# One array for x, the contexts and the first three weights, and four last loads in halves

## The chip, the cores and the metric

The kernel runs on all 8 cores of one Trainium2 chip, each with its own share of the batches and no exchange between them. The metric is device time in microseconds of the slowest core; lower is better. Every core has TensorE (PE in the profile), VectorE (DVE), ScalarE (ACT), GpSimd (POOL), and SyncE (SP), which here only issues DMAs. 16 DMA engines per core move data between HBM and the on-chip memory (SBUF).

## The reference

Three layers act on x of shape 32 x 32 x 256. `ctx` is 32 x 257 x 256.

```python
x = x + xattn(layernorm(x), ctx, ctx, mask, ...)   # 16 heads, 32 queries, 257 keys
x = x + attn(layernorm(x), ...)                    # 16 heads, rotary positions, causal over 32
x = x + ffn(layernorm(x), gate_w, w1, w2)          # 8 experts

# in ffn, C = 256, H = 1024, E = 8, cap = 8 of the 32 tokens of a batch
probs = softmax(x @ gate_w)
top_p, top_idx = top_k(probs over tokens, cap)     # each expert picks 8 tokens of each batch
h = gelu(x[top_idx] @ w1[e])
y = (h @ w2[e]) * top_p
out = zeros.at[top_idx].add(y)
```

## The kernel before, in words

A core takes 4 batches, so x is one tile of 128 rows (4 batches x 32 tokens) by 256. The order of the instructions on every engine is written out by hand, in one function `perceiver`, with a block for each engine and semaphores between them (`d_x`, `d_ctx`, `d_w2` and the like count landed DMAs; a wait is `wait_ge`).

**Loads.** All data comes in by DMAs from two queues, each in the order of its code. SP's (from L317): x, wq, wk, context 1, the constants, contexts 2 and 3, `late` (the weights of the second layer and others, 1544 KB), `bo`, seven of the eight w1 matrices and `w2[3]`, without any wait. Then come three waits on TensorE and GpSimd, because the destinations are memory that earlier data holds: `w2[0]` and `w2[1]` after the last scores (L338), `w1[7]` and `w2[2]` (L342, L343), and `w2[4]` to `w2[7]` (L348) once the last context values are computed. ScalarE's queue: the early constants, the mask, context 0 (L726), wv (L727). A w1 or w2 matrix is 1024 KB, 8192 bytes in each of the 128 partitions.

In memory, before the change, x, wq, wk, wv and the contexts are arrays of their own; the part of one that a DMA takes is one unbroken block, with a row for each partition behind the other: 1024 bytes a row for x, 2048 for the weights, 2064 for a context (two halves of 258 words). The source of a DMA is named by its array (`in_x`, `in_ctx`); in the profile all w1 and w2 loads are `w<-in_w`.

**The first layer.** VectorE normalises x (L894 to L911; GpSimd computes the deviation in between, L839, L841), TensorE turns it (L423), multiplies by wq (L367, `tb<-xT,wq`), then computes the keys of batch 0 from context 0 and wk (L367, `kvb<-ctxT,wk`). For batches 1 to 3 contexts and weights are split into a high and a low part, and a product takes three passes. Of context 1 VectorE makes both parts (L924, L926). GpSimd makes the low parts of wk and wv (L844), and both of context 2. TensorE needs the low part of context 1 at `kvb<-ctxL,wkH`.

**The last layer.** Experts are taken four at a time, as four blocks of 32 columns. `hidden(g, n)` (L647) computes hidden values, `turn_hidden` turns them, and `result(g, half)` multiplies them with w2: 64 matmuls (L666) for a group g, eight slices k of w2 by four experts. Half 0 takes k = 0 to 3, half 1 takes k = 4 to 7. At k = 0 each expert's matmul waits for its w2 matrix. Group 1 (experts 4 to 7) writes `scores` and is followed by the last sums (L694, L698), the copies and the store.

Of the kernel before, what the change touches and what calls it, by code (L numbers as in the profile page):

```python
# [22 lines left out]
BATCHES, S, D = 32, 32, 256  # L23
B = BATCHES // CORES
KEYS = 257
KP = KEYS + 1
H, DK = 16, 16
E, CAP, HID = 8, 8, 1024
EPS = 1e-5
NEG = -10000.0  # L30
P = 128
C = D // P
# [4 lines left out]
HC = HID // P  # L37
EG = NQ
# [68 lines left out]
def perceiver(nc, a, out):  # L107
    with ExitStack() as ctx:
# [6 lines left out]
        def sem(name):  # L115
            return ctx.enter_context(nc.semaphore(name))
# [32 lines left out]
        w2 = [laid(f"w2_{e}", e * HC * D, [HC, D]) for e in range(EG)]  # L149
# [3 lines left out]
        at = 3 * C * B * KP  # L153
# [6 lines left out]
        wq, wk, wv = (laid(n, k * C * D, [C, D]) for k, n in enumerate(("wq", "wk", "wv")))  # L160
        at = 3 * C * D
# [55 lines left out]
            sem(n) for n in ("d_x", "d_early", "d_cst", "d_wk", "d_wq", "d_wv", "d_late", "d_bo", "d_mask", "d_out"))  # L217
        d_ctx = [sem(f"d_ctx{b}") for b in range(B)]
        d_w1, d_w2 = ([sem(f"d_w{n}_{e}") for e in range(E)] for n in (1, 2))

        bc = [(b, c) for b in range(B) for c in range(C)]
        name = "{}{}".format
# [94 lines left out]
        @block.sync  # L317
        def _(sp):
            sp.dma_start(x_sb[:], a["x"]).then_inc(d_x, 16)
            sp.dma_start(wq[:], a["wq"]).then_inc(d_wq, 16)  # L320
            sp.dma_start(wk[:], a["wk"]).then_inc(d_wk, 16)

            def load_context(b):
                sp.dma_start(ctxT[:, b], a["ctx"][b]).then_inc(d_ctx[b], 16)

            load_context(1)
            sp.dma_start(cst[:, EARLY:], a["consts"][:, EARLY:]).then_inc(d_cst, 16)
            for b in range(2, B):
                load_context(b)
            sp.dma_start(late[:], a["late"]).then_inc(d_late, 16)  # L330
            sp.dma_start(bo[:], a["bo"]).then_inc(d_bo, 16)
            for e in range(E - 1):
                sp.dma_start(w1[e], a["w1"][e]).then_inc(d_w1[e], 16)
            sp.dma_start(w2[EG - 1], a["w2"][EG - 1]).then_inc(d_w2[EG - 1], 16)

            sp.wait_ge(*pe_s("s15"))
            for e in range(2):
                sp.dma_start(w2[e], a["w2"][e]).then_inc(d_w2[e], 16)  # L338

            sp.wait_ge(*pe_o("o3"))  # L340
            sp.wait_ge(*pool_r("p31"))
            sp.dma_start(w1[E - 1], a["w1"][E - 1]).then_inc(d_w1[E - 1], 16)  # L342
            sp.dma_start(w2[2], a["w2"][2]).then_inc(d_w2[2], 16)  # L343

            sp.wait_ge(*pe_v("v3"))
            sp.wait_ge(*pe_c("vlast"))
            for e in range(EG, E):
                sp.dma_start(w2[e], a["w2"][e]).then_inc(d_w2[e], 16)  # L348
            sp.wait_ge(*dve_y("f0"))
            sp.wait_ge(*act_y("f1"))  # L350
            sp.dma_start(out, fin).then_inc(d_out, 16)
            sp.wait_ge(d_out, 16)

        @block.tensor
        def _(pe):
# [303 lines left out]
            def result(g, half):  # L659
                pe.wait_ge(*(act_ht if half == 0 else dve_ht)(f"t{g}"))  # L660
                for k in range(half * HC // 2, (half + 1) * HC // 2):
                    for j in range(EG):
                        e = g * EG + j
                        if k == 0:
                            pe.wait_ge(d_w2[e], 16)
                        m = mm(y_bank[g][Q * j:Q * (j + 1), 0:D], hidT[g][:, k, Q * j:Q * (j + 1)], w2[e][:, k],  # L666
                               start=(k == 0), stop=(k == HC - 1))
                if half:
                    m.then_inc(pe_y.sem, 1)
# [12 lines left out]
            turn_hidden(0)  # L682
            hidden(1, 1)
            result(0, 0)
            result(0, 1)
            turn_hidden(1)

            pe.wait_ge(*dve_y("y0"))
            for n in range(2):
                mm(out_bank[n][:, 0:P], selT[:, 0], ys[:, 0, n * P:(n + 1) * P], start=True, stop=False)  # L690
            result(1, 0)
            result(1, 1)
            for n in range(2):
# [496 lines left out]
```

## Time and profile before

| | us |
|---|---|
| two runs shown | 79.41 and 88.01, median 83.71 |
| the profiled execution | 79.92 |
| its span, slowest core (7) | 78.1 |
| fastest core's span | 76.6 |
| TensorE busy, core 7 | 69.6 (89%) |
| DMA moved | 21.09 MB, mean 270 GB/s |

A span is the time from the first to the last instruction of a core; the time of the run holds some 1.8 us more. A row of a timeline or chain gives the start in us from the span's start and then a duration. "SPq" and "ACTq" are the queues' issuing of DMAs, which is not the transfer: that ends with the landing, told as us from issue. The idle time in square brackets is what the engine stood still just before, with what ended it.

### The profile page before, as it was taken

The page shows a single profiled execution, that of the slowest core. Times are in us where ns is not written, and L with a number is a line of the kernel's source. Part 1 is how long each engine was busy: PE and PEld are TensorE (multiplying, and loading weights), DVE is VectorE, ACT ScalarE, POOL GpSimd, SP SyncE. Part 2 cuts the span into 40 slices and gives each one's busy share as a digit, 9 for nine tenths or more (in the row PEclk, how much of TensorE's full clock was granted, in tenths as well). Part 3 has the DMA queues.
Part 4 walks back from the last instruction along what each step waited for, and adds up shares of the span by engine and source line. Part 5 has one row for each costly group of instructions (what it writes and reads, how often), then busy time and mean ns, then how long its engine had stood idle before and what let it go on. Part 6 is the DMA issues. An engine that isn't in the chain of part 4 may idle for free.

```text
span 78.1 us, 1966 instructions; the slowest of 8 cores (76.6 to 78.1 us)
## 1 busy us (share of the span) xinstructions
PE 69.6 (89%) x788; PEld 45.2 (58%) x788; DVE 42.0 (54%) x144; ACT 30.7 (39%) x84; POOL 15.1 (19%) x28
## 2 busy tenths in 40 slices
PE   3968995999999999999979997997599999999970
PEld 1315834979985978776867553652332354676550
DVE  1047669469159469945759888678842221023030
ACT  0601660961974927930012965212371352020030
POOL 2053089600019000410052910030000000000000
PEclk9999999999999999999999999999999999999999
DMA  0969999899999999999999999999999997000001
GB/s 3 246 163 258 264 345 312 307 322 338 356 335 323 340 365 344 323 352 327 352 319 327 348 340 344 323 373 335 335 365 335 348 335 277 38 8 0 0 0 67
DMA packets 4192, 21.09 MB, mean 270 GB/s; under 512 B 468, under 2 KB 984, under 8 KB 2008
## 3 DMA queue, kind: packets, MB, share of 16 engines
q1 hardware_dynamic: 3744, 20.37, 78.5%
q10 hardware_dynamic: 440, 0.61, 2.7%
q8 instruction: 6, 0.10, 0.5%
q14 instruction: 2, 0.02, 0.1%
HBM read 20.84 MB, written 0.13 MB: 268 GB/s over the span
## 4 chain that ended last, share of the span: by engine, by line
PE 67%; DVE 13%; DMA 11%; issue 2%; ACT 2%; SPq 2%; DVEq 0%
DMA ctxT<-in_ctx 11%; PE kvb L367 8%; PE scores L367 6%; PE tb L454 5%; PE scores L647 5%; PE scores L666 5%; PE kvb L666 4%; PE obk L367 3%; PE kvb L647 2%; PE obk L647 2%; DVE ctxL L926 2%; PE obk L472 2%; PE scores L479 2%; PE scores L443 2%; PE scores L546 2%
## 5 line engine op out<-in xcount | busy, mean ns | idle before, releaser
L715 ACT ACTIVATE probs<-scored,nmax 128x257 f32<-128x257 f32 x16 | 7.9, 499 | 0.6 <-DVE nmax L936 0.6
L936 DVE CUSTOM_DVE_ANT_0 scored<-scores,mask_all 128x257 f32<-128x257 f32 x16 | 5.8, 417 | 0.0
L362 PE MATMUL obk<-zeros 128*128 128x512 bf16 x11 | 4.0, 545 | 1.2 <-DVE zeros L906 1.2
L454 PE MATMUL tb<-cst,probs 128*128 128x128 f32 x32 | 4.5, 279 | 0.0
L362 PE MATMUL scores<-zeros 128*128 128x512 bf16 x18 | 4.4, 379 | 0.0
L844 POOL TENSOR_TENSOR ctxL<-ctxT,ctxH 128x516 fp32r<-128x516 f32 x2 | 2.6, 1293 | 8.1 <-ACT ctxH L755 8.0
L722 ACT ACTIVATE pT<-tb 128x512 f32<-128x512 f32 x5 | 3.0, 598 | 2.8 <-PE tb L454 2.6
L947 DVE COPY v<-kvb 128x512 f32<-128x512 f32 x3 | 2.1, 692 | 3.7 <-PE kvb L367 3.7
L706 ACT ACTIVATE kT<-kvb,cst 128x258 f32<-128x258 f32 x4 | 1.9, 476 | 5.3 <-PE kvb L367 5.3
L454 PEld LDWEIGHTS tb<-cst,probs 128*128 128x128 f32 x32 | 3.5, 141 | 0.6 <-issue 0.2
L647 PE MATMUL scores<-w,xin 128*32 128x512 f32 x32 | 3.8, 598 | 0.0
L666 PE MATMUL scores<-w,hidT 128*32 128x256 f32 x64 | 3.7, 380 | 0.0
L839 POOL TENSOR_TENSOR var<-mv,eps 128x1 f32<-128x1 f32 x3 | 0.6, 190 | 16.0 <-DVE mv L896 16.0
L666 PE MATMUL kvb<-w,hidT 128*32 128x256 f32 x64 | 3.6, 379 | 0.0
L768 ACT ACTIVATE kblk<-roped,cst 128x128 f32<-128x128 f32 x8 | 2.5, 389 | 3.0 <-DVE roped L1041 3.0
L362 PEld LDWEIGHTS obk<-zeros 128*128 128x128 bf16 x11 | 1.4, 134 | 3.4 <-issue 1.9
L666 PEld LDWEIGHTS kvb<-w,hidT 128*32 128x32 f32 x64 | 2.1, 110 | 1.8 <-issue 0.6
L715 ACT ACTIVATION_READ_ACCUMULATOR probs<-scored,nmax 128x1 f32 x16 | 3.0, 189 | 0.0
L1139 DVE COPY ys<-kvb 128x256 f32<-128x256 f32 x1 | 0.4, 425 | 4.6 <-PE kvb L666 4.6
L362 PEld LDWEIGHTS scores<-zeros 128*128 128x128 bf16 x18 | 1.8, 107 | 1.9 <-issue 0.4
L666 PEld LDWEIGHTS scores<-w,hidT 128*32 128x32 f32 x64 | 2.0, 110 | 1.3
L367 PE MATMUL scores<-xT,late 128*128 128x128 f32 x16 | 2.2, 280 | 0.5 <-DVE xT L1012 0.5
(224 smaller groups left out, 159.8 us busy)
## 6 DMA issues: line engine op xcount, KB each, us to landing
w<-in_w SPq DMA_DIRECT2D x16, 1024.0 KB, 22.1
late<-in_late SPq DMA_DIRECT2D x1, 1544.0 KB, 12.3
ctxT<-in_ctx SPq DMA_DIRECT2D x3, 258.0 KB, 8.5
ctxT<-in_ctx ACTq DMA_DIRECT2D x1, 258.0 KB, 6.3
wq<-in_wq SPq DMA_DIRECT2D x1, 256.0 KB, 3.2
wk<-in_wk SPq DMA_DIRECT2D x1, 256.0 KB, 6.2
wv<-in_wv ACTq DMA_DIRECT2D x1, 256.0 KB, 8.4
bo<-in_bo SPq DMA_DIRECT2D x1, 256.0 KB, 12.5
```

The lines of the kernel that those rows point to most:

```text
L362: mm(bank[:], zeros[:, 0:P], zeros[:], start=True, stop=True)
L367: m = mm(out, *terms[n], start=(n == 0), stop=(n == len(terms) - 1))
L454: m = pe.transpose(tb[h][:, o:o + P], probs[:, h, gg, kt * P:(kt + 1) * P], ident)
L647: m = mm(o[Q * j:Q * (j + 1), :], xin[:, c, e], w1[e][:, c, n * 512:(n + 1) * 512], start=(c == 0), stop=(c == C - 1))
L666: m = mm(y_bank[g][Q * j:Q * (j + 1), 0:D], hidT[g][:, k, Q * j:Q * (j + 1)], w2[e][:, k], start=(k == 0), stop=(k == HC - 1))
L706: A(kT[:, c, b], key_bank(b, c)[:, 0:KP], ACT.Identity, bias=bk[:, c:c + 1]).then_inc(act_k.sem, 1)
L715: A(probs[:, h, r % 2, 0:KEYS], scored[:, i % RING], ACT.Exp, bias=nmax[:, i:i + 1], scale=-1.0, accum_out=rsum[:, b, r:r + 1]).then_inc(a ...
L722: A(pT[:, h].rearrange("p g k n -> p (g k n)"), tb[h][:], ACT.Copy).then_inc(act_t.sem, 1)
L768: A(kblk[:, c].rearrange("p b (h k) -> p b h k", h=8)[:, :, h], roped[:, 0, c].rearrange("p (b k) -> p b k", b=B), ACT.Copy, scale=k_("hea ...
L844: return TT(low, full, f32(high), ALU.subtract).then_inc(pool_w.sem, 1)
L936: dve.tensor_tensor_reduce(scored[:, i % RING], sbk[r][:, 0:KEYS], mask_all[:, b, 0:KEYS], -1.0, 3e38, ALU.add, ALU.min, accum_out=nmax[:, ...
L947: dve.tensor_copy(v[:, b].rearrange("p k n -> p (k n)"), value_bank(b)[:]).then_inc(dve_v.sem, 1)
```

## The change

Two parts. First, each of the last four loads (`w2[4]` to `w2[7]`) is issued as two DMAs: the first halves (k = 0 to 3, 4096 bytes a partition) of all four, then the second halves, each half with a semaphore of its own. The matmuls of group 1 at k = 4 wait for the second halves. Second, x, wq, wk, the four contexts and wv are laid side by side, row by row, in one array `front` of 128 rows by 3856 words (15,424 bytes a row), and the eight loads read column ranges of it. Their order, queues, sizes and destinations in SBUF stay.

```diff
+        d_w2_rest = {e: sem(f"d_w2_rest_{e}") for e in range(EG, E)}
...
-            for e in range(EG, E):
-                sp.dma_start(w2[e], a["w2"][e]).then_inc(d_w2[e], 16)
+            for half, landed in enumerate((d_w2, d_w2_rest)):
+                ks = slice(half * HC // 2, (half + 1) * HC // 2)
+                for e in range(EG, E):
+                    sp.dma_start(w2[e][:, ks], a["w2"][e][:, ks]).then_inc(landed[e], 16)
...
+                        if g and k == HC // 2:
+                            pe.wait_ge(d_w2_rest[e], 16)
...
-    maps = [{**every, "x": np.ascontiguousarray(x[n].reshape(P, D)),
-             "ctx": np.ascontiguousarray(ctx[n].reshape(B, P, C * KP)),
+    wq, wk, wv = (tiled(i[f"L0_xattn_W{n}"].T) for n in "qkv")
+    maps = [{**every, "front": np.concatenate([x[n].reshape(P, D), wq, wk, *ctx[n].reshape(B, P, C * KP), wv], axis=1),
              "mask": np.ascontiguousarray(mask[n])} for n in range(CORES)]
...
+    front, at = a["front"], 0
+    for n, width in [("x", D), ("wq", C * D), ("wk", C * D)] + [(f"ctx{b}", C * KP) for b in range(B)] + [("wv", C * D)]:
+        a[n] = front[:, at:at + width]
+        at += width
+    a["ctx"] = [a[f"ctx{b}"].rearrange("p (c k) -> p c k", c=C) for b in range(B)]
...
-    a["ctx"] = a["ctx"].rearrange("b p (c k) -> b p c k", c=C)
```

On SP's queue, at its end, the last four weight loads and the store stand before the change like this (`w_4_67` to `w_7_70` are `w2[4]` to `w2[7]`):

```order
L348 DMA w_4_67<-in_w 128x2048 [waits pe_c,pe_v]
L348 DMA w_5_68<-in_w 128x2048
L348 DMA w_6_69<-in_w 128x2048
L348 DMA w_7_70<-in_w 128x2048
L351 DMA out<-fin 128x256 [waits act_y,dve_y]
```

and with the change like this:

```order
L351 DMA w_4_67<-in_w 128x1024 [waits pe_c,pe_v]
L351 DMA w_5_68<-in_w 128x1024
L351 DMA w_6_69<-in_w 128x1024
L351 DMA w_7_70<-in_w 128x1024
L351 DMA w_4_67<-in_w 128x1024
L351 DMA w_5_68<-in_w 128x1024
L351 DMA w_6_69<-in_w 128x1024
L351 DMA w_7_70<-in_w 128x1024
L354 DMA out<-fin 128x256 [waits act_y,dve_y]
```

Four DMAs of 2048 words a partition have become eight of 1024; nothing else stands between them and the store.

On TensorE, in the middle of the second group of results (k = 3, then k = 4), the change's rows are:

```order
L671 MATMUL scores<-w_6_69,hidT_83 32x256
L671 MATMUL scores<-w_7_70,hidT_83 32x256
L671 MATMUL scores<-w_4_67,hidT_83 32x256 [waits d_w2_rest_4,dve_ht]
L671 MATMUL scores<-w_5_68,hidT_83 32x256 [waits d_w2_rest_5]
L671 MATMUL scores<-w_6_69,hidT_83 32x256 [waits d_w2_rest_6]
L671 MATMUL scores<-w_7_70,hidT_83 32x256 [waits d_w2_rest_7]
```

The same six instructions stand there before, at L666, with the wait `dve_ht` on the third and none on the others; what is new are the four waits `d_w2_rest`.

## Rows read from the trace of the kernel before

**Rows 1.** Page of core 7: span, and the DMA engines' busy tenths in 40 slices.

```profile
span 78.1 us, 1966 instructions; the slowest of 8 cores (76.6 to 78.1 us)
...
DMA  0969999899999999999999999999999997000001
```

**Rows 2.** Span and mean granted clock of three cores.

```profile
core 0: 77.9 us, clock 1.000
...
core 4: 77.4 us, clock 1.000
core 5: 76.9 us, clock 1.000
```

**Rows 3.** Chain of waits, core 7 (start us, us, what): its first load.

```profile
2.10 8.34 DMA ctxT<-in_ctx
```

**Rows 4.** Chain of waits, core 5: its first load.

```profile
0.74 3.37 DMA x_sb<-in_x
```

**Rows 5.** Timeline, idle before in brackets: cores 0 (two rows), 4 (one), 7 (four).

```profile
9.47 1.11 PE L367 MATMUL kvb<-ctxT,wk 128*128 128x258 f32 x4 [1.33 <-DMA ctxT<-in_ctx]
...
11.04 0.70 DVE L926 TENSOR_TENSOR ctxL<-ctxT,ctxH 128x516 fp32r<-128x516 f32 x1
...
9.01 1.11 PE L367 MATMUL kvb<-ctxT,wk 128*128 128x258 f32 x4 [0.64 <-DMA ctxT<-in_ctx]
...
10.47 0.92 DVE L924 CAST ctxH<-ctxT 128x516 fp32r<-128x516 f32 x1 [1.35 <-DMA ctxT<-in_ctx]
...
11.37 1.28 POOL L844 TENSOR_TENSOR wvL<-wv,wvH 128x512 fp32r<-128x512 f32 x1 [0.27 <-ACT wvH L741]
11.42 1.78 DVE L926 TENSOR_TENSOR ctxL<-ctxT,ctxH 128x516 fp32r<-128x516 f32 x1
...
13.26 0.51 PE L367 MATMUL kvb<-ctxL,wkH 128*128 128x258 f32 x2 [0.89 <-DVE ctxL L926]
```

**Rows 6.** Windows, cores 0 and 7; at the end granted clock, DMA share, GB/s.

```profile
core 0: us, PE busy (x) PEld busy (x) DVE busy (x) ACT busy (x) POOL busy (x), PEclk, DMA share, GB/s
1.50:3.50 2.00, 2.00 (x6) 0.76 (x5) 0.06 (x1) 0.85 (x1) 0.00 (x0) 1.00 0.82 222
3.50:5.50 2.00, 1.69 (x7) 0.46 (x4) 0.95 (x4) 0.44 (x1) 1.18 (x3) 1.00 0.89 56
5.50:9.50 4.00, 2.35 (x16) 1.54 (x16) 2.83 (x7) 1.60 (x4) 0.71 (x2) 1.00 0.87 291
...
core 7: us, PE busy (x) PEld busy (x) DVE busy (x) ACT busy (x) POOL busy (x), PEclk, DMA share, GB/s
...
3.50:5.50 2.00, 1.74 (x7) 0.50 (x4) 0.63 (x3) 0.43 (x1) 0.80 (x3) 1.00 0.93 173
5.50:9.50 4.00, 3.31 (x21) 2.67 (x22) 3.21 (x7) 1.35 (x4) 1.05 (x1) 1.00 0.94 258
```

**Rows 7.** Line L348, core 7: issues in ns, first and last start us; landings.

```profile
L348 SPq DMA_DIRECT2D w<-in_w x4: 442/563/696, 36.4 to 38.1; - x4
...
DMA to landing us min/median/max: 22.3/26.1/29.6
```

**Rows 8.** Chain of waits, core 7: TensorE's two groups of results.

```profile
65.85 3.45 PE kvb L666 x64
...
70.77 3.59 PE scores L666 x64
```

**Rows 9.** Core 5: the line L348, then its chain of waits.

```profile
L348 SPq DMA_DIRECT2D w<-in_w x4: 447/542/695, 35.3 to 37.1; - x4
...
DMA to landing us min/median/max: 23.4/27.3/30.8
...
69.51 3.59 PE scores L666 x64
```

**Rows 10.** DMA issues, core 7: count, KB each, median us to landing.

```profile
ctxT<-in_ctx SPq DMA_DIRECT2D x3, 258.0 KB, 8.5
...
wv<-in_wv ACTq DMA_DIRECT2D x1, 256.0 KB, 8.4
```

More of the change, by code:

```diff
@@ L1166 @@
         "consts": np.ascontiguousarray(np.concatenate(columns + [tables()], axis=1)),
-        "wq": tiled(i["L0_xattn_Wq"].T), "wk": tiled(i["L0_xattn_Wk"].T), "wv": tiled(i["L0_xattn_Wv"].T),
         "late": tiled(np.concatenate(late, axis=1)),
```

## The prediction

> **What bounds the kernel now.** I read the page first [rows 1]: a span of 78.1 us on the slowest core, and DMA engines that are busy for nine tenths and more in nearly every slice of 1.95 us until the 34th of 40, where they fall off. TensorE is as full (the table above), at the full granted clock. So the whole stream of loads and TensorE's work run side by side, and the question is who waits for whom at the two ends that the change touches. The cores differ by 1.5 us, 76.6 to 78.1 [rows 1, 2]; since they do the same work, that difference must arise somewhere, and the chains of waits say where. On core 7, the slowest, the chain starts with the load of context 1: issued at 2.10, landed at 10.44, then VectorE's split of it (L924, L926), then TensorE at 13.26 [rows 3, 5]. On core 0 it is context 0, which lets TensorE begin the keys at 9.47 [rows 5]; on core 5 it is x, landed at 4.11 [rows 4]. From about 13 us on no DMA stands in these chains: the rest is TensorE with short stretches of VectorE and ScalarE. So the first 13 us decide between the cores, and what the front loads do there passes on one for one, if nothing later waits for a DMA.
>
> How much can be had there? TensorE stands still for 1.33 us on core 0 before the first keys, 0.64 on core 4, and 0.89 on core 7 before the low part of context 1 [rows 5]. The loads themselves are slow in one place: on core 0 they move 222 GB/s from 1.5 to 3.5, 56 from 3.5 to 5.5, 291 in the 4 us after that; on core 7 it is 173 and then 258 [rows 6]. The engines' share stays at 0.89 in the stretch with 56 GB/s, so packets were under way and long, rather than missing.
>
> **The change, part by part.** *The halved loads.* Four loads of 1024 KB (L348) become eight of 512 KB, first halves first. In the trace of core 7 the four were issued from 36.4 on, the last at 38.1, and landed 22.3 to 29.6 us after their issues: the first at 58.7, the last at 67.7 [rows 7]. TensorE takes them up at 70.77 [rows 8]. So nothing waits for them: 3.1 us to spare. The tightest core is 5: last landing 37.1 + 30.8 = 67.9, use at 69.51 [rows 9], 1.6 us. With nobody waiting, an earlier first half gains 0. What can it cost? SP issues four more, about 0.56 us each [rows 7]: 2.3 us until about 41; behind them on SP's queue is only the wait for the result and the store at 76, so the cover is 35 us. On TensorE four matmuls in the middle of the group get a wait each, and no instruction is added. The two groups of 64 take 3.45 and 3.59 us [rows 8]; each already contains waits that are met, so I bound the four new ones by that difference, 0 to 0.14 us, and take 0, as the four at the head of the first group lie inside its 3.45.
>
> The rate of smaller pieces: three of the four loads, 3.15 MB, landed in 67.7 - 58.7 = 9.0 us, 350 GB/s, so all four took 12.0 us, from 55.7. The lowest rate that I find for queued loads of 256 KB, once they run, is 258 GB/s [rows 6]; with it the 4.19 MB take 16.2 us and the last half lands at 71.9. It is needed half a group after 70.77, at 72.6. On core 5 the same 4.2 us more make 72.1 against 69.51 + 1.8 = 71.3, a wait of 0.8 us on a core that has 78.1 - 76.9 = 1.2 us in hand [rows 1, 2]. So 0 even then.
>
> A rule speaks against this part: the Trainium skill, "DMA: Bandwidth & Descriptors", "Rules for kernel authors", asks for at least 1 MiB a DMA for the best bandwidth, and these fall to half of it. By that rule the late landing of the last paragraph comes about; the sum bears it, and it is why the third rival below has a chance at all.
>
> *The front array.* x, wq, wk, the four contexts and wv keep their issues, order, queues, sizes and destinations; each is now 128 pieces that lie 15,424 bytes apart (256 + 512 + 512 + 4 x 516 + 512 words), where it was one block of 128 to 258 KB. Removed or added instructions: none. What the pitch does to a load's time the trace of before does not show, since no load in it has one, so I bound it. On the good side: the slow stretch goes. On core 0, 2 us at 222 instead of 56 GB/s are 0.33 MB, which at 291 is 1.1 us. On the bad side: the stretch is paid longer (second rival, up to 2.1 us). Nearest by kind are the context loads, whose rows are 2064 bytes and so stood at odd places already: three on SP take a median of 8.5 us from issue to landing, wv on the other queue, with 2048-byte rows, 8.4 [rows 10]. That is the row it is nearest to, and it says that where a row starts makes no visible difference: I take 0, and keep -0.9 (below) and +2.1.
>
> Against this part stands a second rule: the Trainium skill, same page, "How a descriptor splits into AXI transactions", says a read must begin at a 256-byte boundary, so that what lies between the boundary and the data is fetched for nothing. The pitch is 60 x 256 + 64 bytes, so x, wq and wk, which began at boundaries, now begin 96 bytes past one on average. Over 3 x 128 rows that is 37 KB, at 258 GB/s 0.14 us; by that rule the sum would be 80.1 before the correction below, and 79.8 after it.
>
> *Sum.* The profiled execution's own time is 79.92 (78.1 of span and 1.8 around it). Halves 0, waits 0, front array 0: 79.92. The runs shown are 79.41 and 88.01 with a median of 83.71; the profiled one stands 4 us under that median and by the lower of them. I forecast for executions like 79.41 and 79.92, whose middle is 79.67: **79.7 us**. Two per cent, about what a measurement of this kernel tells from no change, is 1.6 us: 78.1 to 81.3.
>
> **The rivals.** *First, the slow stretch at 3.5 to 5.5 goes* (chance 0.27). For it: all early loads would lie in one place, and a row pitch that is no power of two may spread reads that now meet; the stretch is there on both cores shown but of very different depth, so it is not a fixed price of starting. Against it: nothing says that it is the layout that makes it; 20 MB of other loads are unaffected. Price: core 0 gains 1.1 of its 1.33 idle, 77.9 to 76.8; core 4 its 0.64, 77.4 to 76.8; core 7 the 0.89 before context 1's low part, 78.1 to 77.2; core 5, on which x leads, stays at 76.9 [rows 2, 5]. The slowest is then 77.2, 0.9 less, and the time 78.8. To pass 2% x too would have to land 0.7 us earlier than the 3.37 us after its issue that core 5 shows [rows 4], and so on all cores; I give 0.07 to that.
>
> *Second, slower: scattered rows are read at a lower rate.* Place: the loads up to context 1 on core 7. That load takes 8.34 us from issue to landing [rows 3], most of it behind others in the queue, and VectorE stands still for it for 1.35 us [rows 5], so a delay passes on whole. At four fifths of the rate the landing is a quarter of 8.34, 2.1 us, later: 81.8. It decides from 1.6 us on, a rate lower by 16%. For it: the rate can fall far below its mean, to 56 [rows 6]; every load of the front now touches all of 1.97 MB instead of a block. Against it: pieces keep their sizes, and the same queues move 291 GB/s right after the slow stretch. Chance 0.14, of which 0.11 beyond 2%.
>
> *Third, the last halves come late.* Only if the rate falls below 258 GB/s at the end; at 230, 4.19 MB take 18.2 us from 55.7, landing at 73.9 against 72.6 on core 7: +1.3, 81.0. Chance 0.03.
>
> *One accident beside them*: on core 7 L926 takes 1.78 us, on core 0 0.70; on core 7 it runs beside GpSimd's L844 (11.37 to 12.65) [rows 5]. A shift of landings by half a us can take this 1.1 us away or bring it to another core. It widens each case by some tenths.
>
> **How the numbers follow.** My forecast has 0.56, the first rival 0.27, the second 0.14, the third 0.03. The forecast's own range is 79.2 to 80.4. To leave out no more than 2 in 10 the range goes down to 78.5, below the first rival's 78.8, and up to 81.3: outside are 0.07 below, 0.11 of the second rival and 0.02 of the third above. Faster by over 2%: 0.07. Slower by over 2%: 0.13. Within: 0.80.
>
> **What would show it.** In the changed kernel's profile: the last landing of the halves between 66 and 69 us, and no wait of TensorE on a DMA in the L671 groups; context 1 landing at 9.3 to 10.8 us on the cores; GB/s from 3.5 to 5.5 us again under 180. If instead all cores show over 200 there, and TensorE's idle before the first keys is gone, it is the first rival. If x lands later than 4.2 us and context 1 after 12, it is the second. My forecast is wrong if the spans of the cores move by more than 1 us together.

## The result, and the profile after

The change made the kernel slower by about 1%: the ratio of the times is 1.0096, 95% interval 1.0057 to 1.0134. In many runs of these kernels, before and after, some cores had a lower granted clock and took longer; the ratio leaves such runs out, and the spans of the experiments are of cores at 0.99 or more alone, the landings and rates in their table of cores at 0.97 or more. In time: 79.53 for the profiled execution, 79.94 on the mean of the eight runs that count, against 79.18 (79.02 to 79.41) for five of the kernel before in the same comparison. I had forecast no change, and the time rose by 0.8 us, so the direction was missed. That 79.7 lies near the measured time is luck: my base was 0.5 us too high, because the profiled 79.92 was above every one of those five runs.

The page of the profile after (core 3, the slowest, slices of 1.94 us; the last row counts packets):

```profile
span 77.7 us, 1971 instructions; the slowest of 8 cores (76.8 to 77.7 us)
...
DMA  0989899999999999999999999999899999500001
GB/s 7 236 132 272 230 326 372 291 305 368 338 354 346 279 371 329 338 346 354 321 342 354 316 338 350 342 312 346 276 357 289 274 336 382 215 40 8 0 0 68
DMA packets 4768, 21.09 MB, mean 272 GB/s; under 512 B 532, under 2 KB 1048, under 8 KB 3096
```

Against [rows 1] the DMA engines now stay busy for one slice longer, to about 68 us. The packets have become more by 576 (4192 before): the halves make two of 4096 bytes of each of 512 rows of 8192, and 64 more for four more DMAs. The cores' spans:

```profile
core 0: 77.6 us, clock 1.000
core 1: 76.8 us, clock 1.000
core 2: 77.2 us, clock 1.000
core 3: 77.7 us, clock 1.000
core 4: 77.6 us, clock 1.000
core 5: 77.6 us, clock 1.000
core 6: 77.5 us, clock 1.000
core 7: 77.2 us, clock 1.000
```

Before they went from 76.6 to 78.1 [rows 1]; now five of the eight are within 77.5 to 77.7, and the lowest is 76.8. One execution each does not tell 1%: the slowest of before is even above the slowest of after. What the single profile does show is where the loads got slower. DMA issues of core 3 (KB each, median us from issue to landing):

```profile
ctxT<-in_front SPq DMA_DIRECT2D x3, 258.0 KB, 10.0
ctxT<-in_front ACTq DMA_DIRECT2D x1, 258.0 KB, 7.4
wq<-in_front SPq DMA_DIRECT2D x1, 256.0 KB, 3.8
wk<-in_front SPq DMA_DIRECT2D x1, 256.0 KB, 7.3
wv<-in_front ACTq DMA_DIRECT2D x1, 256.0 KB, 10.0
```

On core 7 of before the contexts on SP's queue took 8.5 us and wv 8.4 [rows 10]; here it is 10.0 and 10.0. Core 3 is among the worst: over the eight cores the contexts took 8.4 on the mean before and 9.4 after, wv 8.3 and 9.2. That core's windows (at the end granted clock, DMA share, GB/s):

```profile
1.50:3.50 2.00, 2.00 (x6) 0.76 (x5) 0.00 (x0) 0.86 (x1) 0.00 (x0) 1.00 0.75 178
3.50:5.50 2.00, 2.00 (x7) 0.60 (x4) 0.84 (x3) 0.43 (x1) 1.02 (x3) 1.00 0.99 163
5.50:9.50 4.00, 3.11 (x18) 1.82 (x17) 3.02 (x7) 1.47 (x4) 0.84 (x1) 1.00 0.91 242
```

The slow stretch from 3.5 to 5.5 is still there, and what comes behind it is slower than it was on either core of [rows 6]: 242 GB/s against 291 and 258. The engines' share, 0.91, is as high as before. The chain of waits of this core begins with context 0, and the timeline has context 1 late as well (idle before in brackets):

```profile
1.78 7.37 DMA ctxT<-in_front
...
9.28 1.11 PE kvb L370 x4
```

```profile
9.28 1.11 PE L370 MATMUL kvb<-ctxT,wk 128*128 128x258 f32 x4 [0.89 <-DMA ctxT<-in_front]
...
12.02 0.43 DVE L929 CAST ctxH<-ctxT 128x516 fp32r<-128x516 f32 x1 [3.02 <-DMA ctxT<-in_front]
```

Averaged over the eight cores of each profile, the first keys begin at 9.21 us instead of 8.74, TensorE's first product with the low part of context 1 at 12.97 instead of 12.62, context 0 lands 7.29 us after its issue instead of 6.73, and from 5.5 to 11.5 us a core moves 261 GB/s instead of 304. x, first in the queue, lands as before: 2.8 us after issue in both. The chain of waits starts with context 0 on seven of the eight cores and with x on the eighth; before it did so with context 0 on four (0, 1, 3 and 4), with context 1 on core 7 and with x on two, and on core 2 no DMA stood in it.

The last loads, core 3 (issues in ns with minimum, median, maximum; landings), and then its chain:

```profile
L351 SPq DMA_DIRECT2D w<-in_w x8: 373/1426/4668, 36.1 to 48.8; - x8
...
DMA to landing us min/median/max: 20.9/23.7/27.3
```

```profile
65.35 3.45 PE kvb L671 x64
...
70.28 3.59 PE scores L671 x64
```

Eight issues no longer take 0.4 to 0.7 us each as the four of [rows 7] did, but up to 4.7: SP stood in them for 15.7 us, and the last was issued at 48.8. The last halves landed at 68.6 to 70.5 on the eight cores, where the last whole loads had landed at 67.0 to 68.3. Still nobody waited: on core 3 half 1 is needed at 70.28 + 1.8 = 72.1, and no wait of TensorE in these groups is on a DMA. But the smallest time to spare over the cores shrank from 1.5 us (core 5 before) to 0.7 (core 1: landing at 70.4, use at 71.1).

### The profile page after: what moved, and what is told of

Read it like the earlier page. It is cut to its first block, busy times and chain, and to the rows that moved or that the text cites. A ratio compares the mean times of both kernels' runs of the same rounds, so it can differ in the third digit from the quotient of the medians.

```text
span 77.7 us, 1971 instructions; the slowest of 8 cores (76.8 to 77.7 us)
## 1 busy us (share of the span) xinstructions
PE 70.1 (90%) x788; PEld 45.1 (58%) x788; DVE 40.4 (52%) x144; ACT 30.9 (40%) x84; POOL 14.7 (19%) x28
## 3 DMA queue, kind: packets, MB, share of 16 engines
q1 hardware_dynamic: 4320, 20.37, 79.7%
## 4 chain that ended last, share of the span: by engine, by line
PE 70%; DVE 11%; DMA 9%; issue 3%; ACT 2%; ACTq 1%; DVEq 0%
PE kvb L370 10%; DMA ctxT<-in_front 9%; PE scores L370 6%; PE tb L457 5%; PE scores L650 5%; PE scores L671 5%; PE kvb L671 4%; PE obk L370 4%; PE kvb L650 2%; PE obk L650 2%; PE obk L475 2%; PE scores L446 2%; PE scores L549 2%; PE scores L435 2%; PE tb L622 2%
## 5 line engine op out<-in xcount | busy, mean ns | idle before, releaser
L365 PE MATMUL obk<-zeros 128*128 128x512 bf16 x11 | 4.9, 632 | 1.2 <-DVE zeros L911 1.2
```

Source lines behind the costliest of these rows:

```text
L365: mm(bank[:], zeros[:, 0:P], zeros[:], start=True, stop=True)
```

## The experiments

All experiments but two have the last loads whole, and change only how the arrays lie in memory on the host's side; their instructions are those of the kernel before. The two, e1 and e16, have halves. A ratio of whole runs could be given for four of them, and none is clear of 1: e1 0.990, e3 0.995, e10 1.018 (0.986 to 1.051), e11 1.030 (0.998 to 1.061). So I take the spans of single cores, from every run of a kernel, and set their mean against that of the kernel before on the same chip in the same session. The standard error of a difference is about 0.15 us (0.2 for e11). e1 to e4, e5 to e8 and e9 to e12 ran on three different chips, e13 to e18 on a fourth, so two layouts of different groups compare only by way of before. The kernel before has 76.87 (109 cores) beside e1 to e4, 76.72 (37) beside e5 to e8, 76.70 (45) beside e9 to e12, 76.81 (35) beside e13 to e16, 76.72 (44) beside e17 and e18. "Context" is the median landing of the contexts on SP's queue, us from issue, mean of the cores of one profile; GB/s is the mean of the same cores from 5.5 to 11.5 us. For before they are 8.4 and 304, for the change 9.4 and 261. (The expectations of e9 and e10 give rates over this stretch on a scale on which before had 283 and the change 246; compare them by the difference.)

| run | how the pieces lie | span | over before | context | GB/s |
|---|---|---|---|---|---|
| e1 | as before, last loads halved | 76.88 | 0.0 | 8.3 | 301 |
| e2 | the front array (15,424 bytes a row) | 77.57 | +0.7 | 9.7 | 256 |
| e3 | apart and compact, 64 bytes more a row | 76.73 | -0.1 | 8.3 | 295 |
| e4 | front array, 16,640, pieces at 256-byte boundaries | 77.66 | +0.8 | 10.0 | 248 |
| e5 | one array, block after block | 76.74 | 0.0 | 8.2 | 297 |
| e6 | eight arrays, 15,424 each | 77.49 | +0.8 | 9.9 | 265 |
| e7 | eight arrays, 4096 each | 76.94 | +0.2 | 8.5 | 272 |
| e8 | front array, 61,696 | 76.84 | +0.1 | 8.9 | 277 |
| e9 | front array, 30,848 | 77.20 | +0.5 | 9.5 | 268 |
| e10 | front array, 16,384 | 77.32 | +0.6 | 9.1 | 246 |
| e11 | eight arrays, 7712 each | 77.54 | +0.8 | 8.9 | 269 |
| e12 | x and weights 15,424, contexts compact | 76.95 | +0.2 | 9.1 | 285 |
| e13 | front array, 61,696, again | 76.74 | -0.1 | 9.0 | 274 |
| e14 | front array, 123,392 | 77.95 | +1.1 | 10.2 | 239 |
| e15 | contexts 15,424, x and weights compact | 76.87 | +0.1 | 9.0 | 288 |
| e16 | as e3, and halves | 76.77 | 0.0 | 8.7 | 289 |
| e17 | front array, 65,792 | 77.05 | +0.3 | 9.5 | 258 |
| e18 | front array, 20,736 | 76.88 | +0.2 | 9.1 | 286 |

One thing the table shows beside the spans: every layout with rows 4096 bytes or more apart has a lower rate (239 to 288) than every compact one (289 to 304; before, e1, e3, e5 and e16), also where the span does not rise. Where the rate stays at 272 or more the span is at most 0.2 us longer; below that it is 0.3 to 1.1. So part of a lower rate costs nothing, and the span alone understates how many pitches are slow to load.

**Which half of the change? e1 and e2.** e1 is the kernel before with the change's lines on `d_w2_rest`; e2 is the change without them:

```diff
-            for half, landed in enumerate((d_w2, d_w2_rest)):
-                ks = slice(half * HC // 2, (half + 1) * HC // 2)
-                for e in range(EG, E):
-                    sp.dma_start(w2[e][:, ks], a["w2"][e][:, ks]).then_inc(landed[e], 16)
+            for e in range(EG, E):
+                sp.dma_start(w2[e], a["w2"][e]).then_inc(d_w2[e], 16)
```

> Only the last four loads are halved; x, the contexts and the weights lie as before. If the front array makes the 1% (theory front): ratio 1.000 +- 0.004, context 0 lands 6.7 us after its issue on the mean of the cores as before, the last landing still moves from about 67.5 to about 69.5 us, and no TensorE wait on a DMA in the last groups. If the halves make it (theory halves): ratio 1.008 to 1.010, with TensorE later in the last groups by some 0.8 us.

> Only the front array; the last loads are whole. Theory front: ratio 1.008 to 1.010, context 0 lands about 7.3 us after its issue, 240 to 250 GB/s from 5.5 to 9.5 us where before has about 275 on the mean of the cores, the last landing at 67.5 to 68. Theory halves: ratio 1.000.

e1 came out level with before, 76.88 against 76.87 (ratio 0.990, interval 0.978 to 1.002), and e2 carries the loss, +0.7. Context 0 landed 6.9 us after issue in e2, not the 7.3 expected, and the last load at 69.1 on the mean, not at 67.5 to 68 (67.7 before, 69.6 in e1): in these profiles each part of the change alone has the loads end later, and with neither did TensorE wait there. The core 1 of e2, DMA issues and then two windows (5.5 to 9.5 and 9.5 to 11.5; GB/s at the end):

```profile
ctxT<-in_front SPq DMA_DIRECT2D x3, 258.0 KB, 10.5
...
wv<-in_front ACTq DMA_DIRECT2D x1, 256.0 KB, 10.4
```

```profile
5.50:9.50 4.00, 4.00 (x23) 2.96 (x22) 2.74 (x6) 1.33 (x4) 0.55 (x1) 1.00 0.93 248
9.50:11.50 2.00, 2.00 (x20) 0.79 (x18) 0.99 (x2) 1.12 (x3) 1.27 (x1) 1.00 0.95 269
```

In the second window core 7 of before moved 345 GB/s. The line L351 of e1 shows that the slow issues belong to the halves, with or without the front array, and its chain that they cost nothing: the last half was needed at 69.30 + 1.8 = 71.1, and had landed at 69.9 (core 5; the least to spare is 0.6 us, on core 1).

```profile
L351 SPq DMA_DIRECT2D w<-in_w x8: 482/1497/5357, 34.8 to 47.6; - x8
...
DMA to landing us min/median/max: 22.4/24.4/27.8
```

```profile
69.30 3.59 PE scores L671 x64
```

**Boundaries or spread? e3 and e4.** e3 keeps separate compact arrays but gives the rows of x, wq, wk and wv the offsets against 256-byte boundaries that they have in the front array; e4 puts every piece of a front array on a boundary. The lines of `kernel` that say how the pieces lie (the code that fills the arrays from such a list is the same in all of these, except e5):

```diff
# e3: (array, words a row, [(piece, its first word)])
+    layout = [("x", D + 16, [("x", 0)]), *((n, C * D + 16, [(n, 0)]) for n in ("wq", "wk", "wv")), *((f"ctx{b}", C * KP, [(f"ctx{b}", 0)]) for b in range(B))]
# e4
+    layout = [("front", 4160, [("x", 0), ("wq", D), ("wk", D + C * D), *((f"ctx{b}", D + 2 * C * D + b * 576) for b in range(B)), ("wv", D + 2 * C * D + B * 576)])]
```

> Separate arrays as before, but a row of x, wq, wk and wv is 64 bytes longer than its data, so that rows begin 0, 64, 128 or 192 bytes past a 256-byte boundary, as in the front array; the arrays stay compact. Last loads whole. If the places of the rows cost the time (theory boundaries): context 0 lands 7.2 to 7.3 us after issue, ratio 1.007 to 1.010. If the wide pitch costs it (theory spread): 6.7 us and ratio 1.000 +- 0.004.

> One array as in the change, but each piece begins at a multiple of 256 bytes (contexts 2304 bytes apart, rows 16,640 bytes apart), contexts too, which they did not before. Last loads whole. Theory boundaries: ratio 1.000 or below it, down to 0.997, context 0 lands at 6.7 us after issue or earlier. Theory spread: ratio 1.007 to 1.010 as with the change, context 0 at 7.2 to 7.4.

The boundaries are out, both ways: off them and compact nothing is lost (-0.1, ratio 0.995, interval 0.985 to 1.004), on them and wide all of it is (+0.8). e3's issues on core 6 read like those of before:

```profile
ctxT<-in_ctx SPq DMA_DIRECT2D x3, 258.0 KB, 8.5
...
wv<-in_wv ACTq DMA_DIRECT2D x1, 256.0 KB, 8.6
```

**One array or wide rows? e5 and e6.**

```diff
# e5: the pieces one after another, each an unbroken block (cut)
+    maps = [{**every, "front": np.concatenate([w.reshape(-1) for w in pieces(n).values()]),
+        a[n] = a["front"][at:at + w.size].rearrange("(p n) -> p n", p=P)
# e6
+    layout = [("x", 3856, [("x", 0)]), *((n, 3856, [(n, 0)]) for n in ("wq", "wk", "wv")), *((f"ctx{b}", 3856, [(f"ctx{b}", 0)]) for b in range(B))]
```

> One array as in the change, last loads whole, but in it the eight pieces lie one behind the other as unbroken blocks. If it is the wide pitch that costs (theory spread): as before, contexts on SP's queue land 8.2 to 8.5 us after issue (9.7 on the mean with the front array), 275 to 300 GB/s from 7.5 to 11.5 us, undisturbed cores' spans about 76.8 on the mean. If it is that the pieces share one array (theory one array): 9.3 us or more, 240 GB/s, 77.4 or more.

> Eight separate arrays, last loads whole, but in each the rows lie 15,424 bytes apart as in the front array. Theory spread: contexts land 9.3 to 10 us after issue, about 240 GB/s from 7.5 to 11.5 us, spans 77.4 to 77.6. Theory one array: 8.2 to 8.5 us and 76.8.

Again both ways: one array without gaps costs nothing, eight arrays with gaps cost all. e5 (core 6), issues and windows:

```profile
ctxT<-in_front SPq DMA_DIRECT2D x3, 258.0 KB, 8.2
...
wv<-in_front ACTq DMA_DIRECT2D x1, 256.0 KB, 8.2
```

```profile
5.50:9.50 4.00, 4.00 (x23) 2.87 (x22) 2.48 (x6) 1.59 (x5) 0.29 (x1) 1.00 0.94 242
9.50:11.50 2.00, 2.00 (x21) 0.78 (x20) 1.28 (x2) 1.37 (x4) 1.48 (x2) 1.00 1.00 322
```

So what makes the loss is that the rows of a piece lie far apart. Whether the cost follows the width was next.

**How much for which pitch? e7 to e11.** Each changes a number: 1024 words a row for e7 and 1928 for e11 in e6's list; 4 x 3856, 30848 // 4 and 16384 // 4 for e8, e9, e10 in the front array.

> Eight separate arrays, last loads whole, rows 4096 bytes apart, between the 1024 to 2064 of before and the 15,424 of the change. If the cost grows with the pitch: contexts land 8.6 to 9.2 us after issue, spans 77.0 to 77.3. If any gap between rows costs the whole of it: 9.5 and 77.5. If only wide ones do: 8.3 and 76.8.

> The front array with rows four times as far apart, 61,696 bytes, three quarters of them empty; last loads whole. If the cost grows with the pitch: contexts land 10.5 us or more after issue, spans above 78.0. If it is used up once rows share nothing: 9.5 to 10 us, 77.4 to 77.7, as with 15,424.

> The front array with rows 30,848 bytes apart, half of each row empty; last loads whole. So far undisturbed cores' spans stood at 77.5 to 77.7 with pitches of 15,424 and 16,640 and at 76.8 with 61,696 (before 76.7 to 76.9). If pitches near 16 KB are bad in themselves (theory particular pitch): 76.7 to 77.0 here, 263 to 280 GB/s from 5.5 to 11.5 us. If the cost goes with the width and the 76.8 was luck (theory width): 77.5 or more, under 250 GB/s.

> The front array with rows exactly 16,384 bytes apart; last loads whole. Theory particular pitch: 77.5 or worse, up to 78.5 if rows a power of two apart meet in the same place of the memory, and under 245 GB/s from 5.5 to 11.5 us. Theory width: 77.5 as well; the two part with the pitch of 30,848.

> Eight separate arrays with rows 7712 bytes apart, half of the change's pitch; last loads whole. Theory width: between the 76.94 of 4096 and the 77.5 of 15,424, so 77.1 to 77.3. Theory particular pitch: 76.7 to 77.0.

4096 bytes cost little or nothing (+0.2), 7712 already all of it, more than either theory gave; 16,384 is not worse than its neighbours, so the power of two is not it. 30,848 came out at 77.20, between the 76.7 to 77.0 of the one theory and the 77.5 of the other; +0.5 is some three times its error, which speaks against a bad place near 16 KB alone. 61,696 is back at before, which speaks against width. Both theories that I had written down had failed; what fitted was a hump between 7 and 31 KB.

**Does the loss divide over the pieces? e12 and e15.** Row length 3856 words for x, wq, wk and wv in the one, for the contexts in the other.

> Eight separate arrays; x, wq, wk and wv with rows 15,424 bytes apart, the contexts unbroken blocks; last loads whole. Four of the eight loads, 896 of 1928 KB, have the change's pitch. If each load pays for its own pitch: about half of the loss, spans 77.0 to 77.2 where the whole is 77.5, contexts landing 8.7 to 9.2 us after issue. If the contexts alone make it: 76.7 to 76.8 and 8.3 to 8.5.

> The complement of the run with wide weights: the four contexts in separate arrays with rows 15,424 bytes apart, x, wq, wk and wv as unbroken blocks; last loads whole. If each load pays for its own pitch: the rest of the loss, +0.4 to +0.6 us over before, since the weights gave +0.25 of +0.7 to +0.8. If the loss comes only when all pieces are wide: +0.2 or less.

+0.2 and +0.1: together less than the +0.7 to +0.8 of all eight, though with errors of 0.15 each that is not far outside chance. The contexts alone do not make it, and it does not look like a price that each load pays for itself. The rates, 285 and 288, lie between the 304 of before and the 265 of e6, where all eight are wide.

**The hump tested: e13, e14, e17, e18.** 61,696 again, double of it, and two neighbours (61696, 123392, 65792 and 20736, each // 4, for the front array's row).

> The front array with rows 61,696 bytes apart, again; last loads whole. If the return at very wide pitches is real (theory hump): undisturbed cores' spans 0.0 to 0.3 us above those of before, contexts on SP's queue landing at 8.5 to 9.0 us after issue. If it was luck (theory width): 0.6 or more above, contexts at 9.5 or more.

> The front array with rows 123,392 bytes apart; last loads whole. Theory hump: 0.0 to 0.3 us above before. Theory width: 0.6 or more above.

> The front array with rows 65,792 bytes apart (257 x 256), last loads whole. If neighbouring pitches behave alike (theory smooth): -0.1 to +0.2 us against before, as 61,696. If the pitch's exact value decides (theory exact value): it may be anywhere from 0 to +1.1, and 0.5 or more says so.

> The front array with rows 20,736 bytes apart (81 x 256), last loads whole. Theory smooth: +0.5 to +0.8 us against before, between its neighbours 16,640 and 30,848. Theory exact value: below +0.3 or above +1.0 would say so, a value between would not tell.

61,696 is harmless to the span in two sessions on two chips, though its rate, 277 and 274, is a tenth below before. 123,392 is the worst of all, +1.1, beside the second of these on the same chip: the hump fell as well. 20,736, between 16,640 (+0.8) and 30,848 (+0.5), costs +0.2, below the bound of 0.3 that I had set for the exact value, if by no more than the error, and its two neighbours were measured on other chips; 65,792 with +0.3 does not tell. That the exact value decides is therefore suggested and not shown; shown is that the loss does not grow steadily with the pitch, by 61,696 and 123,392. The two profiles side by side, e14's core 4 and then e18's core 5, issues and windows:

```profile
ctxT<-in_front SPq DMA_DIRECT2D x3, 258.0 KB, 10.3
...
wv<-in_front ACTq DMA_DIRECT2D x1, 256.0 KB, 10.3
```

```profile
5.50:9.50 4.00, 2.67 (x17) 1.84 (x18) 2.90 (x7) 1.65 (x4) 0.74 (x1) 1.00 0.99 231
9.50:11.50 2.00, 2.00 (x16) 1.29 (x14) 0.00 (x0) 0.81 (x2) 1.27 (x1) 1.00 0.96 219
```

```profile
ctxT<-in_front SPq DMA_DIRECT2D x3, 258.0 KB, 9.7
...
wv<-in_front ACTq DMA_DIRECT2D x1, 256.0 KB, 8.1
```

```profile
5.50:9.50 4.00, 3.14 (x19) 2.24 (x20) 2.76 (x7) 1.60 (x4) 0.71 (x2) 1.00 0.98 274
9.50:11.50 2.00, 2.00 (x18) 1.09 (x20) 1.57 (x2) 1.27 (x3) 1.15 (x1) 1.00 1.09 305
```

The same instructions, the same bytes, 219 against 305 GB/s from 9.5 to 11.5 us.

**A version for use: e16.**

> A version for use: the last loads halved, and the compact separate arrays with 64 bytes more a row for x and the weights, which alone stood 0.14 us under before. If both are harmless and no more: spans within 0.15 us of before, ratio 0.997 to 1.003. If they are worth something together: 0.2 to 0.3 us below.

Level with before. No layout tried beats it beyond the error, so there was nothing to build on.

## Why the prediction was wrong

**The step that failed is the term "front array: 0".** It measured +0.7 us on the cores' spans (e2 against before; the change itself gives 1% of 79, 0.8). I called the contexts the nearest row because their rows of 2064 bytes "stood at odd places already", and concluded from their landing of 8.5 beside wv's 8.4 that the place of a row does not matter [rows 10]. For boundaries that conclusion is right (e3, e4). But the term was about distance, and on that those rows say nothing: the contexts' rows are 2064 bytes apart as well as long, with no gap. A row of the wrong kind had filled the place of an unknown, and with 0 between bounds of -0.9 and +2.1 it was a choice rather than a reading.

**The mechanism stood there as the second rival**, with its sign right: the loads up to context 1 come in slower at the same sizes, and TensorE starts later. Its path was only in part right: I led it through context 1 and VectorE's split, as on core 7, but in the profile after the chain starts with context 0 on seven of eight cores and enters TensorE at the first keys. And its size was too large. I priced four fifths of the rate over the whole 8.34 us; measured were 261 against 304 GB/s after 5.5 us, 14% less, nothing on x, and wq and wk landing 0.3 and 0.4 us later. The delay did not pass on whole: over the eight cores VectorE's split of context 1 begins 0.60 us later (10.79 against 10.19), the first keys 0.47, and the first product with context 1's low part 0.35, in the profiles compared. Part of the delay went into slack. I had read the rate of passing on from core 7, where L926 took 1.78 us (1.64 on core 2, 0.70 on the six others): of the eight cores only it had an idle before that product. The signs that I had set for this rival (x after 4.2 us, context 1 after 12) were made for 2.1 us, and a loss of 0.7 passed under them.

**The first rival**, the slow stretch going, did not happen: 163 GB/s on core 3 in the same 2 us, 121 to 220 on the others. On the mean of the cores it was 132 GB/s before and 162 after, but the compact layouts of e1 and e5 have 131 and 184 as well, so this difference is not the layout's. What makes that stretch was not looked into.

**The rule on boundaries** of the Trainium skill ("DMA: Bandwidth & Descriptors", "How a descriptor splits into AXI transactions"), by which I had +0.14: e3 has those offsets and stands 0.1 under before, with an error of 0.1. If a fetch below the boundary costs time at all here, it is less than this measurement shows.

**The halves**: 0 was right, and so was that no matmul would wait. A step on the way was wrong: I let SP issue all eight by 41 us at 0.56 each and had the last landing between 66 and 69. The rule of at least 1 MiB a DMA (the Trainium skill, the same page, "Rules for kernel authors") had pointed the right way: the last landing came later, in e1, with the halves alone, by 1.9 us (69.6 against 67.7 on the mean), if not by the 4.2 of my estimate. In the changed kernel the last issue began at 48.8 on core 3, and the last landings were at 68.6 to 70.5. With twice the DMAs in the queue the issuing itself stood still, up to 5.4 us in one issue of e1. In the kernel before the same is to be seen early on, and I had not used it: of the three issues of L324 one took 2048 ns, the others 429 and 505, with several loads under way. What saved the forecast is that the second halves are needed 1.8 us after the first and behind SP's queue nothing else waited; in e1 0.6 us was left.

**The base**: 79.67 was the middle of two runs; five of before in the comparison have a mean of 79.18 (beside the experiments such runs took 78.6 to 80.2). A sum against one profiled execution inherits its luck: there a core, 7, had the unlucky meeting of VectorE's split and GpSimd's.

**What stays open** is why one pitch costs more than another. Shown, on the span, are 0 at contiguous rows, +0.2 at 4096, +0.8 at 7712, +0.6 to +0.8 from 15,424 to 16,640, +0.2 at 20,736, +0.5 at 30,848, -0.1 and +0.1 at 61,696, +0.3 at 65,792, +1.1 at 123,392. It is not the width alone, not the sharing of one array, not the 256-byte boundary, not a power of two. The Trainium skill ("DMA: Bandwidth & Descriptors", "Latency and other measured facts") has, for copies within HBM, a rate that falls with the row pitch at large powers of two, from 512 KiB on, and takes streams that meet in the same channels for the likely reason, unverified there. The runs here agree that a pitch can cost rate, and show it at far smaller ones that are no powers of two. That the places of the rows meet in some parts of the memory and not in others would give such a pattern, but no run here looked into the memory, and this is argued and not shown.

## What to carry to other kernels

Pieces that are loaded one by one are best each an unbroken block in memory, also inside a common array, as far as these layouts of one kernel show; laying them side by side in wide rows saves no instruction and can lower the rate, here by 6% to 21% by the length of the row, and not steadily with that length. When a term's unknown is a distance, look for a row whose distance differs; if the trace has none, the forecast belongs between the bounds, not at zero. And read how far a delay passes on from all cores, not from the slowest of one execution.

## What the runs showed that I had not expected

The rate of HBM loads of 2 KB pieces, 256 KB each, ran from 239 GB/s a core between 5.5 and 11.5 us (rows 123,392 bytes apart) to 304 (contiguous, the kernel before), with the instructions, sizes and order the same. And a queue with many loads in it holds up its issuer: eight loads of 512 KB, behind those of 1024 KB still under way, held SP for 15.7 us on core 3, where four of 1024 KB took 0.4 to 0.7 us each on core 7 of before. On every core the first four of the eight went out in 0.4 to 1.3 us each, the fifth took 4.3 to 6.2, and each one after it 2.1 to 3.3. A wait or a store behind such loads on the same queue would have been held with them.
